# Self-attention of a decoder layer: output split read from its bank, k's stack in two operations, turned halves in one product, residual doubled by VectorE

## What was changed

The reciprocals are multiplied into the bank O0 in place, for all batches but the last, and the cast and the subtraction of the split read that bank; the next product into O0 now waits for the subtraction. ScalarE's cast of k writes its four high slots at once, and VectorE makes both low slots in one subtraction in place of copy, subtraction, copy. The product with the sine table takes the halves of each head swapped by a reversed view. VectorE writes the doubled normalised value straight to `acc` (the variance is quartered before its root), GpSimd's addition is gone, and the tile x1 with it.

```diff
+    def normalised(b):
+
+        return on if b == B - 1 else O0
...
-            link.link(nc.gpsimd.tensor_tensor(cols[:, 0:1], mv[:, 1:2], eps[:], ALU.add))
+            link.link(nc.gpsimd.tensor_scalar(cols[:, 0:1], mv[:, 1:2], LN_EPS, 0.25, ALU.add, ALU.mult))
...
-            if j == 3 and live(t - 4):
-                b = t - 4
-                pool.wait_ge(s_x1, b + 1)
-                nc.gpsimd.tensor_tensor(acc[:, b], x1[:], x1[:], ALU.add).then_inc(s_acc, 1)
...
-                at_least(act, s_onlo, b)
                 nc.scalar.copy(on[:], KVB[:]).then_inc(s_Rc, 1)
...
-                nc.scalar.copy(onT[0][:], on[:].rearrange("p (c t) -> p c t", c=KC)).then_inc(s_onhi, 1)
+                nc.scalar.copy(onT[0][:], normalised(b)[:].rearrange("p (c t) -> p c t", c=KC)).then_inc(s_onhi, 1)
...
-                nc.scalar.copy(k3[:, :, 0, 0:DH1].bitcast(F32R),
-                               rot[:, D:D + KV1].rearrange("p (g d) -> p g d", d=DH1)).then_inc(s_khi, 1)
+                nc.scalar.copy(k3[:].rearrange("p g two s -> p g (two s)").rearrange("p g (r s) -> p g r s", r=4)
+                               [:, :, :, 0:DH1].bitcast(F32R),
+                               rot[:, D:D + KV1].rearrange("p (g one d) -> p g one d", one=1, d=DH1)
+                               .broadcast_to([P, G1, 4, DH1])).then_inc(s_khi, 1)
...
-            def table(i, x, y):
-                return rope[:, tab + i:tab + i + 1, x:y].broadcast_to([P, nh, y - x])
-            nc.vector.tensor_tensor(ra, src, table(0, 0, DH1), ALU.mult)
-            nc.vector.tensor_tensor(rb[:, :, 0:half], src[:, :, half:DH1], table(1, 0, half), ALU.mult)
-            return nc.vector.tensor_tensor(rb[:, :, half:DH1], src[:, :, 0:half], table(1, half, DH1), ALU.mult)
+            def table(i):
+                return rope[:, tab + i:tab + i + 1, :].broadcast_to([P, nh, DH1])
+            swapped = src.rearrange("p h (two e) -> p h two e", two=2)[:, :, ::-1, :]
+            nc.vector.tensor_tensor(ra, src, table(0), ALU.mult)
+            return nc.vector.tensor_tensor(rb.rearrange("p h (two e) -> p h two e", two=2), swapped,
+                                           table(1).rearrange("p h (two e) -> p h two e", two=2), ALU.mult)
...
-                at_least(dve, s_onlo, b)
-                nc.vector.tensor_tensor(on[:], O0[:], on[:], ALU.mult).then_inc(s_on, 1)
+                nc.vector.tensor_tensor(normalised(b)[:], O0[:], on[:], ALU.mult).then_inc(s_on, 1)
...
-                nc.vector.tensor_tensor(onT[1][:], on[:].rearrange("p (c t) -> p c t", c=KC), f32(onT[0][:]),
+                nc.vector.tensor_tensor(onT[1][:], normalised(b)[:].rearrange("p (c t) -> p c t", c=KC), f32(onT[0][:]),
                                         ALU.subtract).then_inc(s_onlo, 1)
...
-                nc.vector.tensor_copy(k3[:, :, 0, 2 * DH1:3 * DH1], k3[:, :, 0, 0:DH1])
-                nc.vector.tensor_tensor(k3[:, :, 0, DH1:2 * DH1],
-                                        rot[:, D:D + KV1].rearrange("p (g d) -> p g d", d=DH1),
-                                        k3[:, :, 0, 0:DH1], ALU.subtract).then_inc(s_k3a, 1)
-                dve.wait_ge(s_k3a, t + 1)
-                nc.vector.tensor_copy(k3[:, :, 1, 0:3 * DH1], k3[:, :, 0, 0:3 * DH1]).then_inc(s_k3lo, 1)
+                nc.vector.tensor_tensor(k3[:, :, :, DH1:2 * DH1],
+                                        rot[:, D:D + KV1].rearrange("p (g one d) -> p g one d", one=1, d=DH1)
+                                        .broadcast_to([P, G1, 2, DH1]),
+                                        k3[:, :, :, 0:DH1], ALU.subtract).then_inc(s_k3lo, 1)
...
-                at_least(dve, s_acc, b)
-                nc.vector.tensor_scalar(x1[:], y[:], mv[:, 0:1], cols[:, 0:1], ALU.subtract, ALU.mult)\
-                    .then_inc(s_x1, 1)
-                dve.wait_ge(s_x1, b + 1)
-                nc.vector.scalar_tensor_tensor(out=xn[:], in0=x1[:], scalar=cols[:, 3:4], in1=lnw[:],
+                nc.vector.tensor_scalar(acc[:, b], y[:], mv[:, 0:1], cols[:, 0:1], ALU.subtract, ALU.mult)\
+                    .then_inc(s_acc, 1)
+                dve.wait_ge(s_acc, b + 1)
+                nc.vector.scalar_tensor_tensor(out=xn[:], in0=acc[:, b], scalar=cols[:, 3:4], in1=lnw[:],
...
-                at_least(pe, s_on, b)
+                at_least(pe, s_onlo, b)
                 pe.wait_ge(s_v1, b + 1)
```

More of the change, by code:

```diff
@@ L136, in __init__ @@
             self.onT = split(left, first, "onT", [P, KC, T])
-            self.y, self.x1, self.xn = (left(first, n, [P, D]) for n in ("y1", "x1", "xn"))
+            self.y, self.xn = (left(first, n, [P, D]) for n in ("y1", "xn"))
             self.on = left(first, "on", [P, D])
@@ L212, in self_attention @@
                                                mem.v1)
-    on, onT, y, x1, xn = mem.on, mem.onT, mem.y, mem.x1, mem.xn
+    on, onT, y, xn = mem.on, mem.onT, mem.y, mem.xn
     minus_half, eps, mn, st, mv, cols = (mem.half1, mem.eps1, mem.mn1, mem.st, mem.mv, mem.cols)
@@ L232, in self_attention @@
     s_rq, s_rot, s_v1 = sem("a_q_turned"), sem("a_rotated"), sem("a_v1")
-    s_hi3, s_q3lo, s_k3a, s_k3lo = sem("a_stack_hi"), sem("a_q3_lo"), sem("a_k3_first"), sem("a_k3")
+    s_hi3, s_q3lo, s_k3lo = sem("a_stack_hi"), sem("a_q3_lo"), sem("a_k3")
     s_t3, s_q3T, s_k3T = sem("a_stacks_transposed"), sem("a_q3T"), sem("a_k3T")
@@ L241, in self_attention @@
     s_onhi, s_onlo, s_wout = sem("a_onT_hi"), sem("a_onT_lo"), sem("a_wout")
-    s_y, s_bn, s_mv, s_r, s_x1, s_acc = (sem("a_" + n) for n in ("y", "bn", "mean_var", "inverse_roots", "x1", "acc"))
+    s_y, s_bn, s_mv, s_r, s_acc = (sem("a_" + n) for n in ("y", "bn", "mean_var", "inverse_roots", "acc"))
     s_xn, s_xnT, s_xnhi, s_xnlo = sem("a_xn"), sem("a_xn_transposed"), sem("a_xnT_hi"), sem("a_xnT_lo")
@@ L289, in gpsimd @@
         nc.gpsimd.memset(minus_half[:], -0.5)
-        nc.gpsimd.memset(eps[:], LN_EPS)
+        nc.gpsimd.memset(eps[:], 4.0 * LN_EPS)
         nc.gpsimd.memset(v1[:], 0.0)
```

## The program it belongs to

```python
q = q * cos + _rotate_half(q) * sin          # _rotate_half: concat([-x2, x1])
k = k * cos + _rotate_half(k) * sin
scores = einsum('bhgtd,bhkd->bhgtk', qg, k) / sqrt(DH)
scores = where(causal, scores, finfo.min)
attn = softmax(scores, axis=-1)
ctx = einsum('bhgtk,bhkd->bhgtd', attn, v)
...
x = _layernorm(x + ctx @ Wo.T)               # eps 1e-05
x = _layernorm(x + xattn(x, ...))            # xattn returns rmsnorm'd attention + x: hence 2x
x = _layernorm(x + ffn(x, ...))
```

## Where the time went without the edit

| | before |
|---|---|
| median of 3 runs, us | 1067.3 (1066.34 to 1069.45) |
| span of the profiled execution, us | 1064.7 |
| PE busy, share of the span | 1026.6, 96% |
| DVE busy | 762.2, 72% |
| ACT busy | 501.0, 47% |
| POOL busy | 473.5, 44% |
| TensorE clock granted in the stage, 0 to 270 us | 1.00 |

### Its profile

How to read it: one execution, slowest core, us unless ns; L and a number is a source line. 1 busy time by engine, 2 the same in 40 slices (tenths; PEclk the granted TensorE clock), 3 DMA queues, 4 the chain that set the end, 5 groups by cost and what they waited for, 6 DMA issues and landing times.

```text
span 1064.7 us, 20567 instructions
## 1 busy us (share of the span) xinstructions
PE 1026.6 (96%) x6354; PEld 889.8 (84%) x6354; DVE 762.2 (72%) x2269; ACT 501.0 (47%) x1377; POOL 473.5 (44%) x568
## 2 busy tenths in 40 slices
PE   7899978999989999999999999999999999999998
PEld 6677756888878888898888888888888888888786
DVE  6799989674757675767767676767676767676884
ACT  4888886454424353444343434444443434352522
POOL 8576676599944242423334241424242423242052
PEclk9999999999999999999999999999999999999999
DMA  4302001234265546374737464646464655545202
GB/s 155 130 12 61 2 1 60 70 144 181 82 238 183 209 151 237 123 244 138 251 129 238 144 218 172 221 147 224 169 217 145 219 170 190 202 138 198 70 1 79
DMA packets 44844, 158.72 MB, mean 149 GB/s; under 512 B 4736, under 2 KB 21504, under 8 KB 32128
## 3 DMA queue, kind: packets, MB, share of 16 engines
q0 software_dynamic: 14240, 103.82, 28.1%
q1 hardware_dynamic: 30560, 54.37, 15.2%
HBM read 148.73 MB, written 9.44 MB: 149 GB/s over the span
## 4 chain that ended last, share of the span: by engine, by line
PE 79%; DVE 8%; issue 5%; POOL 3%; DMA 2%; ACT 2%; SPq 0%; POOLq 0%; DVEq 0%; ACTq 0%
PE bank L1950 25%; PE bank L760 20%; PE bank L2112 15%; PE bank L2082 5%; PE bank L2099 5%; PE bank L2130 3%; PE bank L2089 2%; DVE sm L481 2%; DMA ring<-block_sums 1%; POOL sm L322 1%; DMA stage<-in_wq 1%; ACT pr L410 1%; PE bank L573 1%; PE bank L2168 1%; PE bank L686 1%
## 5 line engine op out<-in xcount | busy, mean ns | idle before, releaser
L1341 ACT ACTIVATE pr<-sm,nmx 128x128 f32<-128x128 f32 x256 | 99.9, 391 | 169.6 <-DVE nmx L1597 169.2
L1048 POOL TENSOR_TENSOR bm<-mask,bias 128x512 f32<-128x512 f32 x64 | 85.1, 1331 | 160.5 <-DVE nmx L1597 158.0
L1647 DVE TENSOR_TENSOR acc<-acc,bank 128x512 f32<-128x512 f32 x128 | 86.1, 684 | 79.4 <-PE bank L2112 79.4
L1077 POOL TENSOR_TENSOR pool_gate<-eps 128x1 f32<-128x1 f32 x95 | 37.7, 397 | 235.2 <-PE bank L1950 235.2
L1950 PE MATMUL bank<-ring,wqk_hi 128*128 128x512 f32 x392 | 111.2, 405 | 4.5 <-issue 2.5
L1615 DVE TENSOR_TENSOR wqk_lo<-qk_raw,wqk_hi 128x512 fp32r<-128x512 f32 x98 | 108.0, 1102 | 8.9 <-ACT wqk_hi L1371 8.8
L1334 ACT COPY v<-bank 128x256 f32<-128x256 f32 x124 | 45.9, 370 | 125.8 <-PE bank L760 78.9
L2112 PE MATMUL bank<-wo_hi,at_hi 128*128 128x512 f32 x256 | 101.0, 394 | 1.0 <-DVE acc L1647 1.0
L2112 PE MATMUL bank<-wo_lo,at_hi 128*128 128x512 f32 x256 | 100.3, 392 | 0.0
L2112 PE MATMUL bank<-wo_hi,at_lo 128*128 128x512 f32 x256 | 100.2, 391 | 0.1
L760 PE MATMUL bank<-wv_hi,cT_hi 128*128 128x256 f32 x512 | 88.4, 295 | 0.2 <-DVE wv_lo L1905 0.2
(11 more groups left out here) (296 smaller groups left out, 2601.8 us busy)
## 6 DMA issues: line engine op xcount, KB each, us to landing
ring<-block_sums POOLq DMA_DIRECT2D x96, 1024.0 KB, 5.2
qk_raw<-in_wqk SPq DMA_DIRECT2D x56, 256.0 KB, 5.3
o_raw<-in_wo SPq DMA_DIRECT2D x16, 512.0 KB, 3.3
v_raw<-in_wv SPq DMA_DIRECT2D x15, 512.0 KB, 4.4
block_sums<-stage SPq DMA_DIRECT2D x6, 512.0 KB, 4.2
acc<-in_x POOLq DMA_DIRECT2D x1, 2048.0 KB, 8.2
qk_raw<-in_wqk SPq DMA_DIRECT2D x4, 512.0 KB, 6.2
bias<-in_bias SPq DMA_DIRECT2D x16, 128.0 KB, 2.1
```

The lines of the kernel that those rows point to most:

```text
L1048: nc.gpsimd.tensor_tensor(bm[:, s % 2], mask[:, HALF * (s // HG):HALF * (s // HG + 1), :], bias[:, i:i + 1, :].broadcast_to([P, HALF, T]), ...
L1077: nc.gpsimd.tensor_tensor(pool_gate[:, BLOCKS.index(name):BLOCKS.index(name) + 1], eps[:, 0:1], eps[:, 0:1], ALU.add)
L1341: e = nc.scalar.activation(pr[:, s % 2, k], sm[:, s % 2, k], ACT.Exp, bias=nmx[:, s % 2, k:k + 1], accum_out=sums[:, s % 2, k:k + 1])
L1647: nc.vector.tensor_tensor(acc[:, b], acc[:, b], PX[b % 2][:], ALU.add).then_inc(s_acc, 1)
```

## Forecast, written ahead of the run

VectorE was taken to bound self-attention until TensorE and ScalarE set the pace; about 1.9 us less a batch makes 15 us over eight, of which 9 reach the end: 1058 us, range 1052 to 1064.5.

## Measured

New time over old: 0.9962, so close to no change.

The changed kernel takes 1063.28 us (median of 6 runs, 1062.28 to 1064.66) against 1067.63 us before (6 runs). The ratio is 0.9962, 95% interval 0.9951 to 0.9972: 0.4% or about 4 us faster, less than half of the 9 us forecast. The profiled executions span 1060.3 us after and 1064.7 us before.

The account below looks back on a forecast made before the run.

Parts of the forecast that it names:

- That VectorE set the pace of self-attention before: Self-attention, roughly the first 180 us: VectorE is nearly full, 23.84 us of 25, so its savings should shorten the stage.
- What the change takes off VectorE: Self-attention, per batch: output split 0.6 us less, k's stack 1.0, turned q with k's smaller pair 0.3; about 1.9 in all.
- That 9 of the 15 us, half to two thirds, would reach the end: Whole kernel: 9 of VectorE's 15 us arrive, since ScalarE gains work and TensorE's floor is not much below 23.70.
- That ScalarE's longer cast of k costs 0.3 us a batch: Self-attention, ScalarE: its k copy now writes four copies, which adds some 0.3 us a batch.
- That the new wait of the probability-times-v product costs little: Self-attention, TensorE: little cost, as the output product behind already waited 0.84 us for the low half, now 0.6 us sooner.
- That GpSimd's lost addition helps near the end of the stage: Self-attention's end, where GpSimd queues work for the next stage: one 128x512 addition less per batch helps; no time given.
- The strongest way to the other side: Product waiting for the split, behind ScalarE's longer k copy, stretches TensorE's queue 0.5 us a batch; kernel 1071 us (0.03 slower).

## Looking back

### Why the prediction was wrong

**That VectorE set the pace of self-attention before: right.** It was busy 23.84 of 25 us, and the chain of waits of before runs through VectorE alone in three of the four steady passes.

**What the change takes off VectorE, 1.9 us a batch and 15 us in all: right.** Measured are 1.96 us a steady pass and 15.0 us over the span (762.2 to 747.2). The low half of the split goes through the bank at 686 ns, as forecast from a like instruction; k's single subtraction took 790 ns for an estimated 0.7 us.

**That 9 of the 15 us, half to two thirds, would reach the end: wrong, and this is the step that failed.** 4.4 us came in the profiled executions and 4.35 in the medians. The prediction saw that TensorE and ScalarE stood close behind, at 23.70 and 22.65 of 25 us, but took their loads as the next limit, and a fraction of the saving as what comes through. The next limit was a cycle of waits across engines, only 0.3 us under the mean pass of before (20.38 to 20.07 us). In a pass of the changed kernel TensorE's in-order queue holds it for 13.8 us, from the product of probabilities and v to the scores of a pass's fourth group; then VectorE holds it for 6.2 us, from those scores over the sums of the third and fourth group to the low half of the split, for which the next such product waits. Of the 1.96 us saved, 0.15 us (the turn of q) stands in a stretch that counted already, and the low half, 0.52 us shorter, came into the cycle only by the new wait. Most of the rest turned into waiting: VectorE's idle time before its score instruction went from 3.9 to 8.7 us between 60 and 140 us.

That is the main cause, and it is shown on the changed kernel. With 0.4 us taken off each of the two sums inside the 6.2 us, four passes fell from 80.29 to 79.08 us and the kernel came to 0.9938 of the time before, against 0.9962 for the change itself. With 0.4 us taken off each of three sums outside, which is more work, the four passes took 80.43 us and the kernel 0.9972. With k's stack put back as it was, 0.6 us more VectorE work outside, the first three passes stayed at 20.15 to 20.17 us. How much each of the four parts of the change gained by itself is shown less well.

**That ScalarE's longer cast of k costs 0.3 us a batch: the size was right (307 to 635 ns), the cost was none.** With about 3 us a pass taken off ScalarE's exponentials the pass was still 20.15 us.

**That the new wait of the probability-times-v product costs little, since the output product already waited 0.84 us for the same half: the reason was misread, and the cost is not small beside the gain.** The 0.84 us are idle time of the weight load alone. TensorE was busy with the product of probabilities and v meanwhile (117.62 to 118.69 us in one pass of the trace before), and the half was ready at 118.29; the same 0.84 us stand before this weight load after the change too. The new wait leaves TensorE idle for 0.18 us and starts the product 0.25 us later behind the transposes than before (0.83 for 0.58 us), inside the cycle that sets the pass, which as a whole got 0.31 us shorter. With the split and its waits put back, the kernel took 0.9985 of the time before, so split and wait together did not lose; the wait was not taken away by itself.

**That GpSimd's lost addition helps near the end of the stage: only argued.** The two passes with cross-attention's preparation went from 45.33 to 43.48 us, and the chain of before passes through that addition there (1.00 us at 154.49). But 1.3 of these 1.9 us go away again when the split through SBUF alone is put back; the addition was not put back by itself.

**The strongest way to the other side, TensorE's queue stretched by 0.5 us a batch to 1071 us: did not come.** The 1063.28 us lie inside the range of 1052 to 1064.5, near its upper end; the direction was right and the size was twice too large. That the time lies inside at all is owed to the width of the range: the cycle that set it was in none of the prediction's terms.

### What to carry to other kernels

When one engine is nearly full, its load says how much can be taken off, not how much comes back. Before counting a saving, lay the dependency cycle across engines beside the engine's own queue, and ask of each instruction removed whether it stands between the hand-over to this engine and the hand-over back. Ask the same of each wait that the change adds. A gap that the profile puts down to "issue" may be such a wait; the kernel's semaphores say which. Here 0.8 us in the right place brought as much a pass (0.30 us, on top of the change) as 1.96 us spread over the queue had (0.31 us).

### What the runs showed of the hardware

VectorE's subtraction of k, with both inputs in SBUF, had no fixed length. For 128x256 it took 0.44 us at 13.07 us, where a GpSimd subtraction out of SBUF ended 0.16 us after its start, and 1.00 us at 118.86, where one ran on for 0.73 us (118.27 to 119.59): each time it was through 0.27 to 0.28 us after GpSimd's. In the changed kernel with the split through SBUF again, k's subtraction took 1.30 us on average in the steady passes. Read from a bank, the split's subtraction took 679 to 691 ns, in place of 1209 on average through SBUF in the steady passes; and GpSimd gained as well, its cast of q's stack going from 1382 to 1040 ns in the steady passes (1.38 us at 137.92 before, beside the split's subtraction of 1.22 us at 137.18). The Trainium skill says this in "SBUF — State Buffer", section "Who interferes with whom": a VectorE instruction with two SBUF inputs contends with a GpSimd instruction that reads SBUF, one with at most one does not, outside the modes that use both port pairs. The traces agree, by the numbers above.

The Trainium skill's "Perfetto Trace Analysis", section "Identifying the Most-Contended Engine", advises to find the engine of the highest occupancy, TensorE judged by its share of the peak rate and by its weight loads, and to optimise that one first. Before the change this pointed at VectorE (23.84 of 25 us, weight loads 19.16) and was right for the first 0.3 us of a pass. After it no engine's occupancy picked out the two sums that mattered.
